# Score matmuls of both head pairs side by side, masks on array halves, six scatters a step

### What does this kernel compute?

```python
x = L0_attn_x
x = x + 0.5 * ffn(layernorm(x), ...)      # y = sum of top-8 experts + shared expert
x = x + attn(layernorm(x), P_q, P_k, P_v, P_o)
x = x + 0.5 * ffn(layernorm(x), ...)
# attn:
Q = einsum('bmd,hdk->bhmk', x, P_q); Kt = einsum(..., P_k); Vt = einsum(..., P_v)
logits = where(causal, einsum('bhmk,bhnk->bhmn', Q, Kt) / sqrt(64), -inf)
o = einsum('bhmn,bhnv->bhmv', softmax(logits), Vt)
y = einsum('bhmv,hdv->bmd', o, P_o)
```

### What does the change do?

The scores of both pairs now stand after the second part of the turned probabilities and ahead of the third. The identity and the mask are laid out as two parts of 64 rows on each half of the array, so that each head's mask is two matmuls of 64 rows on its own half. From step 49 on six scatters are issued per step, and the second FFN issues the 38 left, where it issued 68.

```diff
-        def dispatch(i, spaced=True):
-            tile, half = divmod(i, 2)
-            k, t = divmod(tile, CT)
-            if t == 0 and half == 0:
-                pool.wait_ge(idx_done, k + 1)
-            for j in HALVES[half]:
+        def dispatch(lists, spaced=True):
+            for i in lists:
+                tile, j = divmod(i, TOPK)
+                k, t = divmod(tile, CT)
+                if t == 0 and j == 0:
+                    pool.wait_ge(idx_done, k + 1)
                 nc.gpsimd.indirect_dma_start(
...
-GATHER_STEP, ADD_LAG = 3, 4
+GATHER_STEP, SCATTER_STEP, ADD_LAG = 3, 6, 4
...
-                for h in range(2):
-                    diagonal = scores[pair][h][:, :].rearrange("p (a n) -> p a n", a=2)[:, :, 0:P]
-                    mm = nc.tensor.matmul(diagonal, w["ident_b"][:, :], w["mask"][:, :], start=False, stop=True)
+                for part in range(2):
+                    for h in range(2):
+                        side_rows = slice(h * HD, (h + 1) * HD)
+                        diagonal = scores[pair][h][:, :].rearrange("p (a n) -> p a n", a=2)[:, :, 0:P]
+                        mm = nc.tensor.matmul(diagonal, w["ident_b"][side_rows, part, :], w["mask"][side_rows, part, :],
+                                              start=False, stop=(part == 1))
                 mm.then_inc(scores_done, 1)
...
                 if soft:
                     turn_prob(c, k - 1, 0, live)
+                if soft:
+                    turn_prob(c, k - 1, 1, live)
                 if live:
                     score(c, k, 0)
+                    score(c, k, 1)
                 if soft:
-                    turn_prob(c, k - 1, 1, live)
                     turn_prob(c, k - 1, 2, live)
                 if k % QUADS == 1 and k // QUADS + 1 < NB:
                     turn_xn(c, k)
                 if k % QUADS == 1 and k >= LEAD_A:
                     turn_y(c, k)
-                if live:
-                    score(c, k, 1)
                 in_k_bank(c, k)
                 if soft:
                     weigh_values(c, k - 1, live, last)
...
                 if k >= A_DISPATCH:
-                    dispatch(k - A_DISPATCH, spaced=False)
+                    m = SCATTER_STEP * (k - A_DISPATCH)
+                    dispatch(range(m, m + SCATTER_STEP), spaced=False)
...
+            for side in range(2):
+                for part in range(2):
+                    mask = w["mask"][side * HD:(side + 1) * HD, part, :].rearrange("p (a b) -> p a b", a=2)
+                    nc.gpsimd.affine_select(out=mask, in_=mask, compare_op=ALU.is_ge, fill=MASKED, base=part * HD,
+                                            pattern=[[0, 2], [-1, P]], channel_multiplier=1).then_inc(const_step, 1)
+                    pool.wait_ge(const_step, done + 1)
+                    ident = w["ident_b"][side * HD:(side + 1) * HD, part, :]
+                    nc.gpsimd.affine_select(out=ident, in_=ident, compare_op=ALU.not_equal, fill=1.0, base=part * HD,
+                                            pattern=[[-1, P]], channel_multiplier=1)\
+                        .then_inc(w["padded"], 1)
+                    done += 1
+                    pool.wait_ge(w["padded"], 2 * side + part + 1)
 
             waiting = list(FIRST[1:])
...
-                dispatch(i)
+                dispatch(range(4 * i, 4 * i + 4))
...
-            for i in range(dispatched, 2 * SPARSE * CT):
-                if i == dispatched + 3:
-                    rstd_of(in_dense[0])
-                dispatch(i)
+            dispatch(range(dispatched, dispatched + 12))
+            rstd_of(in_dense[0])
+            dispatch(range(dispatched + 12, TOPK * SPARSE * CT))
...
-        w["ident_b"], w["mask"] = sb("ident_b", [P, P], BF16), sb("mask", [P, 2 * P], BF16)
+        w["ident_b"], w["mask"] = sb("ident_b", [P, 2, P], BF16), sb("mask", [P, 2, 2 * P], BF16)
...
-        ffn_second(nc, w, x_all, psum, b, mix_rows, x_rows, y_rows, second, out_v, tiles // (SEQ // P) * (H // 4) - A_DISPATCH,
+        ffn_second(nc, w, x_all, psum, b, mix_rows, x_rows, y_rows, second, out_v, SCATTER_STEP * (tiles // (SEQ // P) * (H // 4) - A_DISPATCH),
```

More of the change, by code:

```diff
@@ L201, in count @@
             pe.wait_ge(route_step, steps_before(order, last + 1))
-            pe.wait_ge(w["padded"], 1)
+            pe.wait_ge(w["padded"], 4)
             take_misc(count_read, 1)
@@ L392, in plan @@
             elif i == 2:
-                dve.wait_ge(w["padded"], 1)
+                dve.wait_ge(w["padded"], 4)
                 ins = V.tensor_copy(scan[:, 0, PAD:], b.cnt_p[:, :])
@@ L1841, in _ @@
             nc.gpsimd.iota(w["tile_i"][:, :], [[P, CT]], base=0, channel_multiplier=CHUNK).then_inc(const_step, 1)
-            nc.gpsimd.memset(w["mask"][:, :], 0.0).then_inc(const_step, 1)
-            nc.gpsimd.memset(w["ident_b"][:, :], 0.0).then_inc(const_step, 1)
+            nc.gpsimd.memset(w["mask"][:, :, :], 0.0).then_inc(const_step, 1)
+            nc.gpsimd.memset(w["ident_b"][:, :, :], 0.0).then_inc(const_step, 1)
             pool.wait_ge(const_step, 9)
             nc.gpsimd.affine_select(out=w["before"][:, :], in_=w["before"][:, :], compare_op=ALU.is_gt, fill=0.0,
-                                    base=0, pattern=[[1, P]], channel_multiplier=-1)
@@ L1847, in _ @@
[L1847 to L1853, removed]
+                                    base=0, pattern=[[1, P]], channel_multiplier=-1).then_inc(const_step, 1)
@@ new lines, in _ @@
+            nc.gpsimd.tensor_copy(w["tile_no"][:, :], w["tile_i"][:, :]).then_inc(const_step, 1)
+            pool.wait_ge(const_step, 11)
+            done = 11
+            for side in range(2):
[10 more added lines that the diff above has]
+                    pool.wait_ge(w["padded"], 2 * side + part + 1)
```

### What does the profiler show before the change?

The page is one execution under the profiler, slowest core; times in us unless marked ns, Lnnn a source line. Parts: engine busy times, 40 slices in busy tenths (PEclk is TensorE's granted clock), DMA queues, the critical chain, the costliest instruction groups (busy, mean ns, idle before and its releaser), DMA issues. The chain is left out here.

```text
span 1611.7 us, 27350 instructions
## 1 busy us (share of the span) xinstructions
PE 1527.9 (95%) x8683; PEld 972.2 (60%) x8683; DVE 1166.4 (72%) x3354; ACT 765.3 (47%) x2105; POOL 723.6 (45%) x1123
## 2 busy tenths in 40 slices
PE   5899999999999899999999998999997999999998
PEld 2444444444888677777777776775446885444443
DVE  4698888765444588989898988765875845768675
ACT  2334223222455578777777776774224552222222
POOL 1000188887222343333334105443883225888730
PEclk9999999999999899999999999999998999999999
DMA  9999545553687111000000001104464884666652
GB/s 185 225 251 247 152 125 143 141 136 84 178 225 206 44 28 28 21 21 21 26 21 25 11 1 37 37 31 95 122 157 135 229 224 111 147 152 145 137 132 65
DMA packets 202043, 181.31 MB, mean 112 GB/s; under 512 B 39408, under 2 KB 154288, under 8 KB 201904
## 3 DMA queue, kind: packets, MB, share of 16 engines
q1 hardware_dynamic: 175056, 132.34, 34.9%
q0 software_dynamic: 16384, 33.59, 7.7%
q10 hardware_dynamic: 10464, 13.63, 2.5%
HBM read 121.83 MB, written 57.67 MB: 111 GB/s over the span
## 5 line engine op out<-in xcount | busy, mean ns | idle before, releaser
L868 ACT ACTIVATE f_hid<-banks 128x512 f32<-128x512 f32 (+1 forms) x264 | 157.6, 597 | 509.1 <-PE banks L828 509.0
L488 POOL DMA_INDIRECT x_rows<-r_xk,r_idx x256 | 265.2, 1036 | 138.6 <-issue 53.4
L890 DVE TENSOR_TENSOR f_hid<-banks,f_hid 128x512 f32<-128x512 f32 (+1 forms) x264 | 181.4, 687 | 144.0 <-ACT f_hid L868 143.8
L840 PE MATMUL banks<-f_hid,wd 128*128 128x512 f32 x528 | 273.3, 601 | 10.5 <-DVE f_hid L903 10.5
L824 PE MATMUL banks<-r_xT_d,gu 128*128 128x512 f32 x528 | 275.6, 604 | 6.1 <-DMA wd<-in_L_ffn_We_down 4.4
L828 PE MATMUL banks<-r_xT_d,gu 128*128 128x512 f32 x528 | 272.7, 598 | 0.0
L903 DVE TENSOR_TENSOR f_hid<-f_mix_wide,f_hid 128x512 f32<-128x512 f32 x256 | 175.7, 686 | 30.2 <-DMA f_mix_wide<-mix_rows 27.8
L840 PEld LDWEIGHTS banks<-f_hid,wd 128*128 128x128 f32 x528 | 99.6, 192 | 143.8 <-issue 120.5
L828 PEld LDWEIGHTS banks<-r_xT_d,gu 128*128 128x128 f32 x528 | 100.6, 191 | 129.4 <-issue 125.6
L824 PEld LDWEIGHTS banks<-r_xT_d,gu 128*128 128x128 f32 x528 | 97.3, 192 | 121.4 <-issue 111.7
L1386 ACT COPY a_probT<-banks 128x512 f32<-128x512 f32 x192 | 106.2, 588 | 102.5 <-PE banks L1249 101.6
(11 more groups left out here) (243 smaller groups left out, 2881.6 us busy)
## 6 DMA issues: line engine op xcount, KB each, us to landing
f_mix_wide<-mix_rows SPq DMA_DIRECT2D x124, 512.0 KB, 6.8
x_rows<-zero ACTq DMA_DIRECT2D x12, 1024.0 KB, 6.7
f1q_xq<-x_rows SPq DMA_DIRECT2D x48, 256.0 KB, 3.2
y_rows<-f1q_yq SPq DMA_DIRECT2D x48, 256.0 KB, 2.5
f2q_xq<-x_rows SPq DMA_DIRECT2D x48, 256.0 KB, 3.2
y_rows<-f2q_yq SPq DMA_DIRECT2D x48, 256.0 KB, 2.6
x_rows<-r_xk,r_idx POOLq DMA_INDIRECT x256
wd<-in_L_ffn_We_down SPq DMA_DIRECT2D x7, 512.0 KB, 10.5
```

The source lines that it names most:

```text
L488: nc.gpsimd.indirect_dma_start(x_rows[:, :], bass.IndirectOffsetOnAxis(ap=b.idx[:, f, CT * k + t, j:j + 1], axis=0), b.xk[:, k, t, :], Non ...
L840: mm = nc.tensor.matmul(acc[:, :], w["wd"][0:rows, 2 * p, :], d.hid[0:rows, g % HIDS, :], start=(p == 0), stop=(p == PAIRS))
L868: nc.scalar.activation(d.hid[0:rows, g % HIDS, :], gate_bank[g % 3][0:rows, :], ACT.Silu)\
L890: nc.vector.tensor_tensor(d.hid[0:rows, g % HIDS, :], up_bank[g % 3][0:rows, :], d.hid[0:rows, g % HIDS, :], ALU.mult).then_inc(gated, 1)
```

### How fast was the old version?

| | before |
|---|---|
| time, median of 3 | 1610.51 us (1609.33 to 1610.93) |
| profiled execution: time, span | 1613.48 us, 1611.7 us |
| PE busy | 1527.9 us, 95% |
| DVE busy | 1166.4 us, 72% |
| ACT busy | 765.3 us, 47% |
| POOL busy | 723.6 us, 45% |
| granted TensorE clock, mean | 0.984 |

### What did the forecast say?

Attention was taken as bound by a chain alternating between TensorE and ScalarE, with both copies bare behind the last third. Sum: 1610.5 + 29 (attention) - 12 (scatters) = 1628 us, range 1596 to 1652; slower 0.68.

### What happened to the run time?

The kernel now needs 2.0% more time.

| | before | after |
|---|---|---|
| time, median | 1609.3 us (1606.41 to 1614.13, 8 runs) | 1641.01 us (1638.96 to 1644.82, 8 runs) |
| ratio | 1 | 1.0195 (95%: 1.0181 to 1.0209) |
| span of the profiled execution | 1611.7 us | 1641.2 us |
| attention, first q matmul to first matmul of the second FFN | 579.23 us | 621.75 us |
| from the first to the sixth group of row transposes of the quads | 23.19 us | 10.79 us |

The kernel is 2% slower. Parts and steps are read from one profiled execution of each kernel. The spans differ by 29.5 us, and the two traces account for it: +0.8 ahead of attention, +42.5 in attention, -1.7 in the dense part that follows it, -12.4 where the quads begin, +0.3 behind them. The -1.7 goes with the granted clock: 0.95 in the last 33 us of that part before, 1.00 in its last 31 us after; why it differs was not tried.

The account below looks back on a forecast made before the run.

Parts of the forecast that it names:

- the last third of the transposes now stands last: Attention: the last third ends 0.65 us later, both copies move with it, about 1.2 us of TensorE idle behind it.
- The mis-sized term: Attention: later last third costs an estimated 0.45 us over 64 steps, +29 us; pairs 1.80 us adjacent, 1.15 us for one.
- What absorbs part of it: Attention steps with other transposes behind the last third, or limited by VectorE, hide part of the delay; 0.45 us estimated.
- The scatters: Second FFN: thirty scatters move into attention, the last comes about 44 us earlier, the 10.04 us wait goes; -12 us.
- The gain from fewer passages between half and whole array: Attention: one pair of idle gaps per step removed at passages between half and whole array, 0.17 + 0.33 us.
- The strongest way to the other side: Attention: ScalarE catches up, TensorE's instructions set the step, gaps save 32 us; 1567 us, likelier near 1600; faster 0.24.

### Why was the prediction right, and what it mis-sized?

The prediction was 1628 us, slower, because TensorE would stand bare (idle, with nothing to run) through two copies of ScalarE in each of attention's 64 steps. 1641.01 us were measured. The direction and the mechanism were right; the cost in attention was too small, by the price of a mask and by what was taken as absorbed.

- **The main cause: the last third of the transposes now stands last.** TensorE transposes the probabilities in three parts, and the weighing of the values may not start before ScalarE has copied the last of them and then v. Before, the scores of pair 1 ran on TensorE during these copies. After, nothing does: the loads of the weighing waited 73.6 us for the copy of v over attention, before 13.1 us. With the scores of pair 1 alone put back behind the last third, that wait was 12.9 us and the kernel took 1612.98 us; with all of the order put back, 1601.44 us; with only the scores of pair 0 put back, 1651.31 us. The wait was forecast at about 1.2 us of idle TensorE a step; TensorE's matmuls waited 1.16 us in a step where VectorE has little to do.
- **The mis-sized term: attention was forecast to grow by 29 us and grew by 42.5 us.** It was 0.65 us a step, thinned to 0.45 us. The 0.65 us came from two adjacent pairs of scores at 1.80 us, against 1.15 us for one. The two pairs take 2.11 us. The mistake was in the mask: it went into the 1.80 us at 0.13 us a pair, what the two loads of the old mask take, but split over the halves of the array it has four loads, and they take 0.32 us. The gap on the way back to the whole array shrank from 0.33 to 0.21 us, which made up for part of that. The step went from 8.41 to 9.22 us, +0.81 us.
- **What absorbs part of it was right in kind and taken too large.** 0.45 of 0.65 us would be 69% of the step's growth left over all steps; measured were 0.66 us (42.5 / 64) of 0.81 us, 82%. As an estimate, about 7 of the missing 13.5 us come from the step's price (0.81 us at 69% over 64 steps is 36 us) and the other 6 to 7 from the absorbing. Each batch row has four steps. In steps 20 to 43 a step with other transposes behind the last third (the second of each row) grew by only 0.25 us, from 9.13 to 9.38 us; the VectorE-heavy third kind by 0.40 us, the first by 0.76 us. The fourth grew by 1.10 us, from 8.43 to 9.53 us, more than the bare step. The 0.3 us above the bare 9.22 us are a second wait, the next point.
- **The second cost was not in the sum.** The scores of pair 0 now wait behind the second part of the transposes, and so behind VectorE's normalising of pair 1. In the fourth kind of step that part waits 0.30 us for it. With the scores of pair 0 put back ahead of the second part this wait is gone and the fourth kind takes 9.59 us beside a bare step of 9.55 us. With this cost alone (pair 1 at its old place) attention took 590.1 instead of 578.7 us, +11.4 us. When the wait for v was taken away by copying v ahead of the last third, the kernel came only to 1619.69 us: the loads of the transposes then waited 21.8 us for the normalising, against 8.4 us. A second loop (last third, copy, exponentials, normalising, second part, scores) seems to have set the pace there; this is read from the waits, no run opened that loop.
- **The scatters: forecast -12 us, which held.** Thirty scatters moved from the start of the second FFN into attention; alone they took the kernel to 0.9914 of before, -13.9 us (11.3 to 16.6). In that run the last scatter started 46.7 us earlier, where 44 us were forecast. In the trace of after the 10.04 us wait of the quads is gone, and the first to the sixth group of row transposes take 12.4 us less. Only the wait had been named for these 12 us; the other 2.3 us lie behind it, most of them in 4.3 us in which TensorE, after it had stood idle, worked at a granted clock of 0.50 (1.2 GHz).
- **The gain from fewer passages between half and whole array was right, and too small to matter.** A passage shows as 0.33 us idle before the first whole-array load behind 64-row scores (0.21 us behind 64-row masks), as 0.16 to 0.17 us in the other direction (0.21 us behind whole-array masks), and as none between 64-row scores and 64-row masks. The Trainium skill states in TensorEngine Tiling (Array Packing), Key Properties, that a change of tiling mode drains TensorE. The trace agrees: of these pairs of neighbours, only those that change the mode have a gap. In the new order the masks on halves made attention 14.0 us shorter (635.7 to 621.8 us), in the old order nothing (578.7 and 578.7 us). It only bought back part of what the order had cost.
- **The strongest way to the other side** had ScalarE catch up, so that the saved gaps counted in full (1567 us). ScalarE could not: it first had to wait for the last third (1.90 us in a late step) and then had both copies to make while TensorE waited for them.

### What carries over to other kernels?

Before work is grouped to save switches of an engine, ask what that work was hiding: the piece that stood between a producer and its consumer on another engine can be worth more there than the switches it costs (here moving the scores of pair 1 alone cost 50.5 us of attention). Look at the order from the slower engine's side: the last transposes are followed by two copies, so independent work has to stand behind them, not ahead of them. And when one wait is taken away, look for the next one close behind it: here taking the first wait away gave back 26 of 43 us.

### What was not expected of the hardware?

Bf16 mask loads of 64 rows took 0.32 us for four (two on each half of the array), while two of 128 rows took 0.11 us; so a mask laid on array halves is no free replacement for one over the whole array, although it saves the idle 0.33 us. The way back to the whole array was shorter behind the masks on halves (0.21 us) than behind the scores of 64 rows (0.33 us). Why it differs was not tried.
